# Last stages of a transformer block on eight cores: other engines and another order for the last mixing, release and normalisation

### What does this kernel compute?

```python
x = L0_attn_x                                     # (8, 2048, 1024), one row of 2048 tokens per core
...
def _L0_attn_ref(x, gamma, Wq, Wkv, W_bilinear, Wo):      # 16 heads of 64
    mu = jnp.mean(x, axis=-1, keepdims=True)
    var = jnp.var(x, axis=-1, keepdims=True)
    xn = (x - mu) / jnp.sqrt(var + LN_EPS) * gamma
    q = xn @ Wq
    kv = xn @ Wkv
    k, v = jnp.split(kv, 2, axis=-1)
...
    q = apply_rotary(q, cos, sin) * DHEAD ** (-0.5)
    k = apply_rotary(k, cos, sin)
    kt = jnp.einsum('bhnd,hde->bhne', k, W_bilinear)
    sim = jnp.einsum('bhid,bhjd->bhij', q, kt)
    attn = jax.nn.softmax(sim, axis=-1)
    out = jnp.einsum('bhij,bhjd->bhid', attn, v)
    return out.transpose(0, 2, 1, 3).reshape(b, n, INNER) @ Wo

def ffn(x, W_r, W_k, W_v, mu_r, mu_k):
    x_prev = jnp.concatenate([jnp.zeros((B, 1, C), x.dtype), x[:, :-1, :]], axis=1)
    xr = mu_r * x + (1.0 - mu_r) * x_prev
    xk = mu_k * x + (1.0 - mu_k) * x_prev
    r = jax.nn.sigmoid(jnp.einsum('btc,dc->btd', xr, W_r))
    k_act = jnp.square(jax.nn.relu(jnp.einsum('btc,dc->btd', xk, W_k)))
    return r * jnp.einsum('btc,dc->btd', k_act, W_v)

x = _layernorm(x + _L0_attn_ref(x, ...), axis=-1)
x = _layernorm(x + ffn(x, ...), axis=-1)
```

### Which lines change?

For the last quarter alone:

- The last block is not copied out of PSUM: the reciprocal reads psL and the product reads psO; four of the eight copies of the spread are on ACT. TensorE waits for the product or the reciprocal before it takes those banks.
- Mixing: ACT writes the chunk from PSUM, shifted by one token and scaled by (1 - mu), once for XK and once for XR, into the four YTB buffers; DVE fills in their first column, and computes mu * x + that, with x read from PSUM. POOL's difference, the copy of the chunk and the copy of its last column are gone.
- The ACT normalisation of tiles 0, 1 and 2 of the second layer norm is issued one step later; tile 3 is normalised by DVE in two halves, by (x - mean) * RS, and each half has its own store.

```diff
--- before.py
+++ after.py
@@ -330,6 +330,8 @@
     PRV = A("PRV", [128, 8], F32, offset=212800)
+    COM = [A(f"COM{x}", [128, 8], F32, offset=208320 + 32 * x) for x in range(2)]
+    BEG = [A(f"BEG{x}", [128, 8], F32, offset=208384 + 32 * x) for x in range(2)]
@@ -422,10 +424,22 @@
+        t_com, t_beg, t_b0, t_bs = sem("t_com"), sem("t_beg"), sem("t_b0"), sem("t_bs")
+        d_last = sem("d_last")
         k_mm, k_rl, k_sq = sem("k_mm"), sem("k_rl"), sem("k_sq")
...
         block = st.enter_context(nc.Block())
+        def shifted(ch, x):
+            return YTB[2 * (ch % 2) + x]
+        def spread_of(copy, q):
+            hh, c0 = q // 2, 256 * (q % 2)
+            for r in (64 * hh, 64 * hh + 32):
+                yield copy(out=RSP[r:r + 32, c0:c0 + 256], in_=RCP[32 * q:32 * q + 32, :])
@@ -505,6 +519,12 @@
                 row = 512 * j + 128 * tt
+                if j == NNT - 1 and tt == 3:
+                    for h in range(2):
+                        y.wait_ge(d_last, h + 1)
+                        y.dma_start(out=out_h[row:row + 128, 512 * h:512 * h + 512],
+                                    in_=ytile(tt, h)).then_inc(s_out[tt], 16)
+                    return
                 y.wait_ge(d_ap, 8 * j + 4 + tt + 1)
@@ -558,7 +578,7 @@
             for tt in range(4):
-                y.wait_ge(s_out[tt], 16 * NNT)
+                y.wait_ge(s_out[tt], 16 * NNT + (16 if tt == 3 else 0))
@@ -668,7 +688,7 @@
                         load_wf(8 * j + 6 + dm // 4)
-                elif kind == "t":
+                elif kind == "t" and job[1] < NNT - 1:
                     _, j, ch = job
@@ -760,6 +780,14 @@
                                in_=bank(job, pp)).then_inc(c_kt, 1)
+                elif kind == "t" and job[1] == NNT - 1:
+                    ch, i = job[2], INDEX[job]
+                    s.wait_ge(t_mm, i + 1)
+                    s.wait_ge(t_d, 2 * i - 2 if ch >= 2 else 2 * NCH * (NNT - 1))
+                    s.wait_ge(t_com, 2)
+                    for x in range(2):
+                        s.mul(out=shifted(ch, x)[:, 1:512], in_=bank(job)[:, 0:511],
+                              mul=COM[x][:, ch:ch + 1]).then_inc(t_bs, 1)
                 elif kind == "t":
@@ -768,10 +796,10 @@
                     normalise(16 + 8 * job[1] + job[3], job[3])
-                elif kind == "w" and job[1] == NNT - 1 and job[2] == 1 and job[3] > 0:
-                    normalise(16 + 8 * job[1] + 4 + job[3] - 1, job[3] - 1)
+                elif kind == "w" and job[1] == NNT - 1 and job[2] == 1 and job[3] > 1:
+                    normalise(16 + 8 * job[1] + 4 + job[3] - 2, job[3] - 2)
                 elif kind == "ln3" and job[1] == NNT - 1:
-                    normalise(16 + 8 * job[1] + 7, 3)
+                    normalise(16 + 8 * job[1] + 6, 2)
                 elif kind == "sq" and job in ACT_SQUARES:
@@ -810,6 +838,11 @@
                     on(job)
+            s.wait_ge(f_rc, NBLK)
+            s.wait_ge(f_ntt, NBLK - 1)
+            for q in range(2, 4):
+                for ins in spread_of(s.copy, q):
+                    ins.then_inc(f_sp, 1)
             for job in LATE + AFTER:
@@ -967,6 +1000,29 @@
                     normalise(16 + 8 * job[1] + 3, 3)
+                elif kind == "t" and job[1] == NNT - 1:
+                    _, j, ch = job
+                    i = INDEX[job]
+                    if ch == 0:
+                        v.wait_ge(t_p0, 1 + NCH * (NNT - 1))
+                        for x in range(2):
+                            v.tensor_tensor(out=BEG[x][:], in0=PRV[:], in1=COM[x][:],
+                                            op=ALU.mult).then_inc(t_beg, 1)
+                        v.wait_ge(t_beg, 2)
+                        v.wait_ge(k_mm, 8 * j)
+                        v.wait_ge(r_mm, 8 * j)
+                    v.wait_ge(t_d, 2 * i - 2 if ch >= 2 else 2 * NCH * (NNT - 1))
+                    for x in range(2):
+                        v.tensor_copy(out=shifted(ch, x)[:, 0:1],
+                                      in_=BEG[x][:, ch:ch + 1]).then_inc(t_b0, 1)
+                    v.wait_ge(t_mm, i + 1)
+                    v.wait_ge(t_bs, 2 * ch + 2)
+                    for x, (mu, dst) in enumerate(((MUKC, XK), (MURC, XR))):
+                        v.wait_ge(t_b0, 2 * ch + x + 1)
+                        v.scalar_tensor_tensor(
+                            out=dst[:, 512 * ch:512 * ch + 512], in0=bank(job),
+                            scalar=mu[:, ch:ch + 1], in1=shifted(ch, x)[:, 0:512],
+                            op0=ALU.mult, op1=ALU.add).then_inc(t_d, 1)
                 elif kind == "t":
@@ -981,7 +1037,7 @@
                     v.tensor_copy(out=PRV[:, ch:ch + 1], in_=yt[:, 512:513]).then_inc(t_p0, 1)
-                elif kind == "td":
+                elif kind == "td" and job[1] < NNT - 1:
                     mix(job[1], NCH - 1)
@@ -1013,6 +1069,14 @@
                         normalise(16 + 8 * j + 7, 3)
+                    else:
+                        st_i = 16 + 8 * j + 7
+                        v.wait_ge(l_rs, st_i + 1)
+                        for h in range(2):
+                            v.tensor_scalar(out=ytile(3, h), in0=ytile(3, h),
+                                            scalar1=MV[st_i % 4][:, 0:1], op0=ALU.subtract,
+                                            scalar2=RS[st_i % 4][:],
+                                            op1=ALU.mult).then_inc(d_last, 1)
@@ -1042,10 +1106,8 @@
                 for q in range(4):
-                    hh, c0 = q // 2, 256 * (q % 2)
-                    for r in (64 * hh, 64 * hh + 32):
-                        v.tensor_copy(out=RSP[r:r + 32, c0:c0 + 256],
-                                      in_=RCP[32 * q:32 * q + 32, :]).then_inc(f_sp, 1)
+                    for ins in spread_of(v.tensor_copy, q):
+                        ins.then_inc(f_sp, 1)
@@ -1055,6 +1117,10 @@
             v.wait_ge(s_const, 32)
+            for x, mu in enumerate((MUKC, MURC)):
+                v.tensor_scalar(out=COM[x][:], in0=mu[:], scalar1=-1.0, op0=ALU.mult,
+                                scalar2=1.0, op1=ALU.add).then_inc(t_com, 1)
+            v.wait_ge(t_com, 2)
             for u in range(0, NU, NPV):
@@ -1066,11 +1132,15 @@
                     spread(u // NTC - 1)
-            release(NBLK - 1)
-            invert(NBLK - 1)
-            spread(NBLK - 1)
+            v.wait_ge(f_pv, NU)
+            v.wait_ge(f_ntt, NBLK - 1)
+            v.reciprocal(out=RCP[:], in_=PSL[:, 0:256]).then_inc(f_rc, 1)
+            v.wait_ge(f_rc, NBLK)
+            for q in range(2):
+                for ins in spread_of(v.tensor_copy, q):
+                    ins.then_inc(f_sp, 1)
             v.wait_ge(f_sp, 8 * NBLK)
-            v.tensor_tensor(out=cs(QT, NPR - 1, NNT - 1), in0=OST[:], in1=RSP[:],
+            v.tensor_tensor(out=cs(QT, NPR - 1, NNT - 1), in0=PSO[:], in1=RSP[:],
                             op=ALU.mult).then_inc(f_ntt, 1)
@@ -1085,9 +1155,9 @@
                     elif job[1] == 4:
-                        t.wait_ge(f_oc, NBLK)
+                        t.wait_ge(f_ntt, NBLK)
                     else:
-                        t.wait_ge(f_lc, NBLK)
+                        t.wait_ge(f_rc, NBLK)
                 elif kind == "v":
@@ -1104,6 +1174,9 @@
                     t.wait_ge(o_ev, INDEX[job] + 1)
+                elif kind == "t" and job[1] == NNT - 1:
+                    t.wait_ge(t_bs, 2 * job[2] + 2)
+                    t.wait_ge(t_d, 2 * INDEX[job] + 2)
                 elif kind == "t":
```

### Where does the old version spend its time?

One profiled execution on the slowest core, in us unless ns is written; L12 is line 12 of the kernel. 1 busy time (PEld: TensorE's weight loads), 2 busy tenths in 40 slices (PEclk: granted clock), 3 DMA queues, 4 the chain that ended last, 5 costly groups with the idle time before them and its releaser, 6 DMA issues.

```text
span 954.5 us, 21745 instructions; the slowest of 8 cores (946.9 to 954.5 us)
## 1 busy us (share of the span) xinstructions
PE 808.5 (85%) x7168; PEld 332.8 (35%) x7168; DVE 546.4 (57%) x982; ACT 640.2 (67%) x680; POOL 307.4 (32%) x374
## 2 busy tenths in 40 slices
PE   0676989899999978878999798899988799996794
PEld 0232333333333323333343333344333334432441
DVE  4473566444665624786355477745547764467743
ACT  1333344577776798897888789788888978871212
POOL 2134365300346422448311223420223342132422
PEclk9798999999999999999999999999999999999697
DMA  7998910000031444610524752052475518638002
GB/s 176 275 208 203 155 34 16 15 1 3 18 81 26 85 108 78 121 28 8 86 35 79 167 122 46 2 90 38 90 162 113 89 19 161 101 84 153 18 2 88
DMA packets 41810, 80.68 MB, mean 85 GB/s; under 512 B 22120, under 2 KB 27624, under 8 KB 36840
## 3 DMA queue, kind: packets, MB, share of 16 engines
q0 software_dynamic: 7088, 39.59, 25.9%
q1 hardware_dynamic: 34616, 39.70, 14.6%
HBM read 102.07 MB, written 8.39 MB: 116 GB/s over the span
## 4 chain that ended last, share of the span: by engine, by line
PE 53%; DVE 15%; issue 12%; ACT 6%; DMA 5%; POOL 5%; SPq 1%; DVEq 0%; POOLq 0%; ACTq 0%
PE psO L1302 9%; PE psA L1280 6%; ACT PB L798 5%; PE psG L1238 5%; PE psF L1250 4%; PE psB L1280 4%; PE psL L1312 4%; DVE RSP L1047 3%; DVE XR L1024 2%; DMA XBF<-XNB 2%; PE psF L1151 2%; PE psG L1227 2%; PE psG L1175 2%; PE psF L1227 2%; PE psG L1132 2%
## 5 line engine op out<-in xcount | busy, mean ns | idle before, releaser
L798 ACT ACTIVATE PB<-psA,CVEC 128x1024 bf16<-128x1024 f32 x256 | 287.8, 1124 | 119.7 <-PE psA L1280 117.9
L798 ACT ACTIVATE PB<-psB,CVEC 128x1024 bf16<-128x1024 f32 x256 | 286.7, 1120 | 0.0
L1302 PE MATMUL psO<-PB,VT 128*32 128x512 bf16 x2048 | 139.8, 387 | 4.9 <-DVE OST L1034 4.1
L1280 PE MATMUL psB<-QT,KTT 64*128 64x512 bf16 x512 | 100.1, 384 | 32.2 <-ACT PB L798 31.8
L1280 PE MATMUL psA<-QT,KTT 64*128 64x512 bf16 x512 | 101.1, 391 | 10.7 <-ACT PB L798 8.6
L623 POOL TENSOR_TENSOR EO<-TROT,TROT 128x512 bf16<-128x512 f32 x62 | 78.5, 1288 | 83.5 <-DVE TROT L902 73.1
L703 POOL TENSOR_TENSOR QT<-OST,RSP 128x512 bf16<-128x512 f32 x31 | 40.7, 1313 | 150.6 <-DVE RSP L1047 148.7
L1047 DVE COPY RSP<-RCP 32x256 f32<-32x256 f32 x256 | 83.5, 326 | 8.2
L1312 PE MATMUL psL<-PB,ONES 128*32 128x256 bf16 x2048 | 82.0, 275 | 0.0
L584 POOL TENSOR_SCALAR RS<-MV 128x1 f32<-128x1 f32 x48 | 16.7, 349 | 184.3 <-DVE MV L835 183.8
L1302 PEld LDWEIGHTS psO<-PB,VT 128*32 128x32 bf16 x2048 | 44.0, 96 | 66.7 <-issue 44.0
(11 more groups left out here) (255 smaller groups left out, 1189.0 us busy)
## 6 DMA issues: line engine op xcount, KB each, us to landing
XTL<-xres SPq DMA_DIRECT2D x16, 512.0 KB, 6.3
XRES<-xres SPq DMA_DIRECT2D x32, 256.0 KB, 4.1
out<-Y SPq DMA_DIRECT2D x16, 512.0 KB, 2.6
WF<-wr POOLq DMA_DIRECT2D x7, 1024.0 KB, 11.3
WF<-wvf POOLq DMA_DIRECT2D x7, 1024.0 KB, 10.5
WF<-wkf POOLq DMA_DIRECT2D x6, 1024.0 KB, 12.0
WF<-wo POOLq DMA_DIRECT2D x6, 1024.0 KB, 13.2
TAB<-tab SPq DMA_DIRECT2D x4, 1024.0 KB, 8.7
```

Of the source, the lines that this page charges most:

```text
L798: s.activation(out=PB[u % (2 * NPV)][:], in_=SBANK[u % 2][:], func=AF.Exp, scale=f32(0.125), bias=CVEC[:, blk:blk + 1]).then_inc(f_exp, 1)
L1280: ins = t.matmul(SBANK[u % 2][:, 512 * hh:512 * hh + 512], KTT[64 * hh:64 * hh + 64, 2048 * pr + 128 * kc:2048 * pr + 128 * kc + 128], QT[ ...
L1302: t.matmul(PSO[32 * q:32 * q + 32, :], VT[:, lo:lo + 32], PB[u % (2 * NPV)][:, 512 * (q // 2):512 * (q // 2) + 512], start=(kc == 0), stop ...
```

### How long did it take before?

| what | value |
| --- | --- |
| median of 3 runs | 960.23 us (958.26 to 1037.53) |
| the profiled execution | 956.01 us, span 954.5 us on its slowest core |
| spans of the cores | 946.9 to 954.5 us |
| mean granted clock of TensorE, per core | 0.962 to 0.970 |
| busy share | PE 85%, ACT 67%, DVE 57%, POOL 32% |
| last matmul of attention (psL) ends | 857.10 us |
| first and last transpose of the last quarter | 883.99 and 889.81 us |
| reciprocal of 128x256, mean of 32 | 1745 ns |
| store of a tile, issue to landing, median | 2.6 us |

### Did it help?

Change in run time: -0.53%.

| | before | after |
| --- | --- | --- |
| median, us | 959.64 (957.69 to 1037.53, 5 runs) | 953.37 (952.61 to 955.10, 5 runs) |
| ratio of the two | | 0.9947, 95% interval 0.9933 to 0.9962 |
| spans of the eight cores in the profiled execution, us | 946.9 to 954.5 | 937.9 to 952.1 |

The account below looks back on a forecast made before the run. The prediction took one engine at a time to bound the last 100 us, so savings add: 2.4 + 4.7 + 4.8 = 11.9 us of 960.23, giving 948 us, range 943.5 to 953.5.

Parts of the forecast that it names:

- The release: Last block's release after the attention: without two copies and with the spread shared, TensorE's product comes 2.4 us sooner.
- The two copies: Copies out of PSUM ahead of the last spread: dropping them takes about 1.1 us off 2.97 us.
- The spread: Eight DVE copies of 2.78 us in the last block: four on ACT in parallel leave about 1.4 us, plus hand-over.
- The mixing: Last quarter's XK and XR: seven steps give 4.0 us, the missing POOL operation ahead about 0.7; 4.7 us less.
- The time for one chunk: From one XR to the next in the last quarter: 2.22 us falls to about 1.65 us, with DVE setting the pace.
- The tail: After TensorE's last product: DVE starts 4.0 us sooner and the last tile takes 0.8 us less; 4.8 us together.
- The gate: ACT's late gate before the last product: with normalisations one step later it is ready, and DVE starts 4.0 us sooner.
- The last normalisation: Last tile's normalisation: about 0.8 us on DVE in place of 1.24 on ACT, without NM (0.36); 0.8 us less.
- The last store: The store that ends the kernel: stays near 2.6 us.
- The rival, TensorE's clock at 1.2 GHz through the last stage: Last stage: nine jobs of eight matmuls at double length cost 15.6 us, time about 964 us; no separate chance given.

### Why was the prediction right in its direction and wrong in its size?

The prediction was 948 us, 11.9 us less than the kernel before; measured were 953.4 us and a ratio of 0.9947, 5.1 us less. The kernel became faster because its part behind the last exponential of the attention took 88.4 us in place of 97.9 (mean of the eight cores), 9.5 us less. Of the 6.8 us that are missing from the forecast, 2.4 were never in that part, and 4.4 were lost in the comparison of the two kernels ahead of it. Two steps failed.

**The larger miss: the change acts on the last 100 us, so the prediction took the time ahead of them as equal and subtracted its whole sum from 960.23 us.** It was not equal in the first measurement. In the profiled executions the last exponential ended at 849.2 to 863.7 us, depending on the core, in the changed kernel, and at 849.5 to 856.1 in the kernel before, so that the slowest core of the changed kernel came 7.6 us later to the code that was changed. The change is not the reason, as far as the runs can tell:

- With only the two small DVE operations that make 1 - mu added, which is all that the change puts ahead of the last quarter, the kernel took 1.0007 (0.9991 to 1.0024) of the time before: at most 2.3 us.
- The new release alone gave 2.0 us, the new mixing alone 3.1, the new last normalisations alone 6.3, and the release and last normalisations together 6.1.
- The same whole kernel, measured again in a later job, took 952.96 us at a ratio of 0.9904 (0.9882 to 0.9925), 9.2 us less, which is what the stretches of the trace say.

So it was the kernel before that was faster in the first measurement. The changed kernel took the same both times (953.4 and 953.0 us). The kernel before took 957.7 to 960.2 us in four runs of the first measurement, two of them taken before the prediction, but 960.0 to 965.4 in 27 runs and 960.0 to 965.6 in 10 runs of the two later jobs. Only 3 of those 37 reached 960.2, so four lucky runs are an unlikely reason. Nor was it one lucky slowest core. The mean of the eight spans, in place of the highest, was 945.9 and 945.8 us for the changed kernel in its two measurements, and 955.3 and 955.9 for the kernel before in the two later jobs: 10.1 us apart in the job that has both. In the first measurement only the profiled execution of the kernel before has its cores on record. Their mean is 952.1, below each of the 37 later ones (952.8 and up). What made the kernel before faster there stays open: a faster chip should have helped the changed kernel too, no trace of the kernel before was kept from the later jobs, and the runs do not tell the chip from the time of the job.

**The smaller miss: the sum itself was too large by 2.4 us, 11.9 forecast and 9.5 in the stretches.** Most of it is a term that the prediction put at nothing: it held that behind a shortened part everything only shifts and that the savings add, and did not look at the key products behind the mixing (+1.8 us) nor at the cost of the split store (+0.5 us). Point by point:

- The release: forecast 2.4 us, measured 2.10. The two copies went as forecast. The spread was put at about 1.4 us; DVE needed 1.23 for its four copies, ACT 1.68 for its own, and the product waited 0.59 us for ACT.
- The mixing: forecast 4.7 us, measured 4.97 (0.56 ahead of the first XK, 4.41 from there to the last XR). The time for one chunk, 2.22 us before, was forecast at 1.65 us and is 1.57, all of it DVE. In the kernel before, XR took 1.52 us beside a POOL subtraction, but 0.74 us as the last one, with POOL at rest:

```profile
898.61 1.35 POOL L681 TENSOR_TENSOR TMIX<-YTB 128x512 f32<-128x512 f32 x1 [0.88 <-DVE YTB L978]
...
903.38 0.74 DVE L1024 SCALAR_TENSOR_TENSOR XR<-TMIX,MURC,YTB 128x512 bf16<-128x512 f32 x1
```

  The XR that was issued at 898.99 ended at 900.51, 0.55 us after that subtraction (898.61 + 1.35 = 899.96). So the 1.52 us were not all work: a part of what went was DVE standing still beside POOL, a price that the prediction did not name. The Trainium skill, "SBUF — State Buffer", section "SBUF: two separate sides", says that a VectorE operation with two SBUF inputs and a GpSimd one that reads SBUF share a port pair as an exclusive lock; the trace agrees (1.52 us beside POOL, 0.74 alone). Each XR and XK of the changed kernel takes 0.74 to 0.75 us. There POOL is at rest and one input is in PSUM; no run has the one without the other.
- Missed by the prediction: the key products behind the mixing, +1.8 us. It followed DVE and did not ask who frees the PSUM banks that the next matmuls need. A copy by ACT had freed the banks of the chunks at once; now DVE reads each bank to the end of its chunk. TensorE waits for the banks of the first four chunks before it starts its first 32 key products, and so for XR of the fourth chunk: it starts 6.5 us after the first XK started, where it had started after 2.4. With the mixing changed alone, a core whose clock was up the whole time had the stretch from the last XR to the first gate at 10.20 us, against 9.29 on the cores of the kernel before whose clock was up there: 0.9 us for the late start. A core of the same run with the granted clock at 1.2 GHz for the first products needed 8.31 us for the 32 in place of 6.91: 1.4 us more. The kernel before paid the lower clock there on four of its eight cores (9.76 as the mean of all against 9.29), the changed one on all. That is why the two amounts together, 2.3, exceed the 1.8 by about the 0.5 that was paid before. No run frees the banks sooner with the rest unchanged.
- The tail: forecast 4.8 us, measured 4.71 to the end of the last normalisation. The gate was ready, and DVE took up the last product 0.24 us after TensorE, as forecast. The last normalisation took 1.00 us on DVE in its two halves, where 0.8 was forecast.
- The last store was forecast to stay; it costs 0.51 us more (3.54 us against 3.03, from the end of the last normalisation to the end of the kernel). The two halves come to their queue one after the other, and each takes about 3.0 us to land on core 0, against 2.7 us for the last whole tiles before (medians of issue to landing). The split as the reason is argued: no run normalises the last tile on DVE and stores it in one piece.

```profile
out<-Y SPq DMA_DIRECT2D x2, 256.0 KB, 3.0
```

  The Trainium skill, "DMA: Bandwidth & Descriptors", section "Anatomy of one DMA — SWDGE (gpsimd) path", puts a fixed part of about 2.0 us into each DMA that is issued from the GpSimd queue. This store is issued from another queue, SP; of such a fixed part the trace shows only that half the bytes did not land sooner.
- The rival, TensorE's clock at 1.2 GHz through the last stage, did not come: the stretch from the first gate to the last matmul took 26.55 us before and after. The prediction priced it with nine jobs of eight matmuls, 15.6 us; the stage has sixteen such jobs of 1.73 us, so by the same sum it would have cost 27.7 us.

### What carries over to other kernels?

When an engine takes over reading PSUM in place of a quick copy, follow the banks as well as the engine: the next matmuls may need the banks that it now holds. A store on the path that is cut in halves has to win more from its earlier first half than the second one loses. And where the time is that of the slowest of eight cores and their spans differ by 7 to 15 us in most executions, one trace and four runs do not size a gain of 1%: read the gain from the stretch that was changed, on all cores, and measure both kernels in more than one job.

### What did the runs show of the hardware that had not been expected?

- Eight cores that run the same program on inputs of the same size spread by 14.5 us by the end of the attention (last exponential at 849.2 to 863.7 us in one execution of the changed kernel), of which 11 us are there at the first exponential (170.97 us on core 5, 181.98 us on core 0). The slowest core changes between executions: it was 0, 2, 3, 7 and 2 in the five of the first measurement. Behind the last exponential, the cores of the changed kernel agree within 0.4 us.
- ACT needs 0.42 us for a copy of 32x256 (1.68 for four), DVE 0.31 (1.23 for four).
- On all eight cores of the changed kernel the granted clock fell to 1.2 GHz for 3.4 us at the start of the key products or just behind it (on core 0 from 899.9 to 903.3 us), after TensorE had done the short transposes and stood still for 3.77 us. It had been at 1.2 GHz before, too, on core 0 from 882.8 to 893.0 us. It was back up before the gate and value products, and stayed up through them.
